# New orders of work on all engines, new PSUM banks and other casts by chunk in a graph network kernel

**Profiler page.** The page is one execution under the profiler, slowest core; times in us unless marked ns, Lnnn a source line. Parts: engine busy times, 40 slices in busy tenths (PEclk is TensorE's granted clock), DMA queues, the critical chain, the costliest instruction groups (busy, mean ns, idle before and its releaser), DMA issues.

```text
span 57.5 us, 1152 instructions; the slowest of 8 cores (56.6 to 57.5 us)
## 1 busy us (share of the span) xinstructions
PE 51.9 (90%) x395; PEld 47.3 (82%) x395; DVE 43.8 (76%) x132; ACT 32.8 (57%) x67; POOL 30.9 (54%) x35
## 2 busy tenths in 40 slices
PE   1999769999999995999999999999999999999900
PEld 0343548989999993999999999999999999889900
DVE  2039849999944999999595999999999898355630
ACT  4403244264929976643967997979979880343000
POOL 4004600580099599998999897699666000005300
DMA  0596999988300000000000000000000000001584
GB/s 0 130 335 101 228 279 324 316 215 221 136 11 0 6 0 0 0 0 0 0 0 0 0 0 17 0 0 0 0 0 0 0 0 0 0 11 54 201 321 153
DMA packets 3029, 4.40 MB, mean 77 GB/s; under 512 B 336, under 2 KB 1488, under 8 KB 3024
## 3 DMA queue, kind: packets, MB, share of 16 engines
q1 hardware_dynamic: 3024, 4.33, 26.1%
HBM read 3.28 MB, written 1.05 MB: 75 GB/s over the span
## 4 chain that ended last, share of the span: by engine, by line
PE 72%; DMA 10%; DVE 8%; SPq 2%; issue 2%; ACT 1%; DVEq 0%
PE psum L616 60%; DMA aT<-in_adjT 10%; PE psum L705 5%; PE psum L656 4%; PE psum L739 3%; DVE feat_hi L510 3%; DVE wv_lo L446 2%; SPq L237 1%; DVE feat_lo L501 1%; ACT feat_hi L369 1%; DVE x_pair L578 1%; SPq L240 1%; DVE feat_hi L523 1%; DVE wv_hi L442 1%; DVE aT_rstd L493 1%
## 5 line engine op out<-in xcount | busy, mean ns | idle before, releaser
L304 POOL TENSOR_TENSOR rstd<-mv,minus_half 128x2 f32<-128x2 f32 x8 | 6.5, 818 | 8.8 <-DVE mv L467 8.8
L458 DVE BATCH_NORM_STATS2 stats<-x_pair 128x6 f32<-128x256 f32 x16 | 6.0, 417 | 2.7 <-DMA x_pair<-in_x 2.6
L350 ACT ACTIVATE h<-x_pair,shift,rstd 128x256 f32<-128x256 f32 x12 | 6.6, 596 | 0.8 <-DVE shift L474 0.8
L323 POOL TENSOR_TENSOR feat_lo<-feat,feat_hi 128x512 fp32r<-128x512 f32 x4 | 5.7, 1413 | 1.2 <-DVE feat_hi L523 1.1
L616 PE MATMUL psum<-w_hi,feat_hi 128*128 128x256 f32 x32 | 5.5, 293 | 0.7 <-DVE feat_hi L510 0.7
L314 POOL TENSOR_TENSOR x_pair<-x_pair,b_all 128x512 f32<-128x512 f32 x4 | 6.1, 1513 | 0.0
L628 PE MATMUL psum<-zeros 128*128 128x512 bf16 x12 | 4.7, 577 | 1.2 <-DVE zeros L434 1.2
L337 POOL TENSOR_TENSOR x_pair<-x_pair,agg 128x512 f32<-128x512 f32 x1 | 1.3, 1293 | 8.3 <-ACT agg L422 8.3
L376 ACT ACTIVATE feat<-psum,first 128x256 f32<-128x256 f32 x8 | 3.4, 471 | 3.4 <-PE psum L616 3.4
L616 PE MATMUL psum<-w_hi,feat_lo 128*128 128x256 f32 x32 | 5.2, 286 | 0.0
L616 PEld LDWEIGHTS psum<-w_hi,feat_hi 128*128 128x128 f32 x32 | 4.4, 191 | 1.0 <-DVE feat_hi L510 0.9
(11 more groups left out here) (99 smaller groups left out, 155.0 us busy)
## 6 DMA issues: line engine op xcount, KB each, us to landing
x_pair<-in_x SPq DMA_DIRECT2D x4, 256.0 KB, 4.8
w_raw<-in_w SPq DMA_DIRECT2D x3, 256.0 KB, 6.0
qk<-in_qkT SPq DMA_DIRECT2D x2, 256.0 KB, 7.8
out<-x_pair SPq DMA_DIRECT2D x4, 128.0 KB, 1.9
out<-x_pair SPq DMA_DIRECT2D x2, 256.0 KB, 2.1
aT<-in_adjT SPq DMA_DIRECT2D x3, 128.0 KB, 6.3
wv_raw<-in_wv SPq DMA_DIRECT2D x1, 256.0 KB, 7.5
first<-in_first SPq DMA_DIRECT2D x1, 134.0 KB, 3.7
```

Source lines behind the costliest of these rows:

```text
L304: pool.tensor_tensor(rstd[p][:], mv[p][:, :, 1], minus_half[:], ALU.pow).then_inc(rstd_made[layer], 1)
L323: pool.tensor_tensor(feat_lo[p][:], feat[p][:], feat_hi[p][:].bitcast(F32), ALU.subtract).then_inc(o2_lo_made, 1)
L350: nc.scalar.activation(dst[p][:, g], x_pair[p][:, g], ACT.Relu, bias=shift[p][:, g:g + 1], scale=rstd[p][:, g:g + 1]).then_inc(made, 1)
L458: last = nc.vector.bn_stats(stats[p][:, g, 0:6], x_pair[p][:, g, :])
```

**Old kernel.**

| What | Value |
|---|---|
| median of 3 runs | 60.11 us (59.43, 60.11, 63.63) |
| the profiled execution | 59.37 us |
| its span, slowest core | 57.5 us (56.6 to 57.5 over the cores) |
| TensorE busy | 51.9 us, 90% |
| VectorE busy | 43.8 us, 76% |
| ScalarE busy | 32.8 us, 57% |
| GpSimd busy | 30.9 us, 54% |

**Reference program.**

```python
h = max(layernorm(x), 0)
y = relu(adj @ (h @ W1) + b1)
y = relu(adj @ (y @ W2) + b2)
x = x + adj @ (y @ W3) + b3
h = max(layernorm(x), 0)
q, k = split(h @ Wqk);  v = h @ Wv
w = sum(q * (adj @ (k * mask))) * mask / sqrt(256)
out = x + softmax(w over the 128 nodes)[:, None] * v
# x (64,128,256), adj (64,128,128), W (256,256), Wqk (256,512), all f32
```

**Modification.** The instructions and the engines they run on stay. The order lists of all four compute engines are rearranged, the PSUM banks are assigned anew, the last two results and their stores change places, and the casts that run in two halves are now o1 of pair 1 and o2 of pair 3 (before: o1 of pairs 0 and 1).

```diff
--- before.py
+++ after.py
@@ -25,7 +25,7 @@
 EPS = 1e-5
 BANKS = 8
 EARLY_PAIRS = 1
-BY_CHUNK = {"o1": (0, 1), "o2": ()}
+BY_CHUNK = {"o1": (1,), "o2": (3,)}
 T_BY_GRAPH = (2,)
 UNSCALED = (0, 1)
 MASKED_ON_POOL = (3,)
@@ -39,32 +39,33 @@
 
 
 STORE_ORDER = """
-graph:4 pair:1 graph:5 pair:0 graph:6 graph:7
+graph:4 pair:1 graph:5 pair:0 graph:7 graph:6
 """
 SP_ORDER = """
 x:0 x:1 first:0 adj:1 weight:w1 weight:w2 x:3 adj:3 weight:w3 x:2 adj:2 qk:0 qk:1 b3:0 weight:wv
 """
 PE_ORDER = """
-warm:12 zT:0/0 zT:1/1 o1:0/2 o1:1/3 s2:0/4 s2:1/5 o2:0/6 zT:3/7 o2:1/0 o1:3/1 zT:2/2 s3:0/3 s2:3/4 x1:0/5 o1:2/7
-o2:3/6 s3:1/1 s2:2/3 x1:1/0 s3:3/2 o2:2/4 m:0/5 h2T:0/7 x1:3/6 agg:0/1 m:1 s3:2/3 h2T:1/0 agg:1/4 x1:2/2 h2T:3/6 t:0/7
-t:1/3 t:3/5 h2T:2/1 agg:3/2 agg:2/4 tg:4/0 tg:5/6 v:4/3 turn_w:0/2 v:3/7 v:0/1 turn_p:0/2 v:1/4 v:2/5 v:5/0 v:6/6 v:7/2
+warm:12 zT:0/2 zT:1/4 o1:0/3 o1:1/1 s2:0/0 s2:1/4 zT:3/7 o2:0/5 o2:1/4 o1:3/2 zT:2/6 s3:0/3 s2:3/0 x1:0/3 o1:2/5
+o2:3/0 s3:1/6 s2:2/3 x1:1/4 s3:3/6 o2:2/3 m:0/5 h2T:0/7 x1:3/1 agg:0/4 m:1 s3:2/2 h2T:1/0 agg:1/1 x1:2/3 h2T:3/6 t:0/1
+t:1/4 t:3/2 h2T:2/5 agg:3/3 agg:2/1 tg:4/6 tg:5/3 v:4/4 turn_w:0/5 v:0/6 v:3/3 turn_p:0/7 v:1/5 v:2/1 v:5/7 v:7/4
+v:6/6
 """
 ACT_ORDER = """
-center:0 zT_hi:0 zT_hi:1 o1:0 o1:1 s2:0 h:3 s2:1 zT_hi:3 o2:0 h:2 o1:3 zT_hi:2 s3_hi:0 o2:1 qk_hi:0 s2:3 o1:2 o2:3
-qk_hi:1 s3_hi:1 s2:2 h2:0 h2m_hi:0 s3_hi:3 o2:2 h2:1 h2m_hi:1 m_hi:0 h2T_hi:0 s3_hi:2 h2:3 agg:0 h2T_hi:1 h2m_hi:3
-agg:1 h2T_hi:3 h2:2 h2m_hi:2 h2T_hi:2 agg:3 agg:2 exp:0 p_col:0 scale_v:0
+center:0 zT_hi:0 zT_hi:1 o1:0 o1:1 h:3 s2:0 s2:1 zT_hi:3 o2:0 h:2 qk_hi:0 o1:3 zT_hi:2 o2:1 s3_hi:0 s2:3 o1:2 o2:3
+qk_hi:1 s3_hi:1 s2:2 h2:0 h2m_hi:0 s3_hi:3 o2:2 h2:1 h2m_hi:1 m_hi:0 h2T_hi:0 s3_hi:2 h2:3 agg:1 h2T_hi:1 agg:0
+h2m_hi:3 h2T_hi:3 h2:2 h2m_hi:2 h2T_hi:2 agg:3 agg:2 exp:0 p_col:0 scale_v:0
 """
 DVE_ORDER = """
-stats1:0 aggr1:0 minus_mean:0 stats1:1 aggr1:1 scale_aT:0 center:1 scale_aT:1 w_hi:w1 w_lo:w1 zT_lo:0 w_hi:w2 zT_lo:1 stats1:3 aggr1:3 o1_hi:0 o1_lo:0
-o1_hi:1 o1_lo:1 shift1:3 stats1:2 aggr1:2 aT_hi:0 w_hi:w3 shift1:2 zT_lo:3 aT_hi:1 o2_hi:0 w_hi:wv w_lo:wv o1_hi:3
-o1_lo:3 s3_lo:0 zT_lo:2 o2_hi:1 x1:0 stats2:0 aT_hi:3 aggr2:0 o1_hi:2 o2_hi:3 o1_lo:2 s3_lo:1 shift2:0 x1:1 stats2:1
-aggr2:1 aT_hi:2 h2m_lo:0 s3_lo:3 shift2:1 o2_hi:2 x1:3 stats2:3 aggr2:3 h2m_lo:1 h2T_lo:0 shift2:3 s3_lo:2 m_lo:0 x1:2
-stats2:2 aggr2:2 h2T_lo:1 weigh:0 shift2:2 h2T_lo:3 weigh:2 weigh:3 weigh:1 h2m_lo:2 h2T_lo:2 weigh:6 weigh:7 weigh:4 weigh:5 least:0 p_row:0
-out:3 out:4 out:2 out:5 out:6 out:7
+stats1:0 aggr1:0 minus_mean:0 stats1:1 aggr1:1 scale_aT:0 center:1 scale_aT:1 w_hi:w1 w_lo:w1 zT_lo:0 w_hi:w2 zT_lo:1
+stats1:3 o1_hi:0 aggr1:3 o1_lo:0 o1_hi:1 shift1:3 o1_lo:1 stats1:2 aggr1:2 aT_hi:0 w_hi:w3 w_hi:wv shift1:2 zT_lo:3
+o2_hi:0 aT_hi:1 w_lo:wv o1_hi:3 o1_lo:3 zT_lo:2 s3_lo:0 o2_hi:1 x1:0 aT_hi:3 stats2:0 aggr2:0 o1_hi:2 o2_hi:3 o1_lo:2
+shift2:0 s3_lo:1 x1:1 stats2:1 aggr2:1 aT_hi:2 h2m_lo:0 s3_lo:3 shift2:1 o2_hi:2 x1:3 stats2:3 aggr2:3 h2m_lo:1
+h2T_lo:0 shift2:3 s3_lo:2 m_lo:0 x1:2 stats2:2 aggr2:2 h2T_lo:1 weigh:0 shift2:2 h2T_lo:3 weigh:3 weigh:2 weigh:1
+h2m_lo:2 h2T_lo:2 weigh:7 weigh:6 weigh:4 weigh:5 least:0 p_row:0 out:3 out:4 out:2 out:5 out:7 out:6
 """
 POOL_ORDER = """
-pow1:0 pow1:1 w_lo:w2 pow1:3 pow1:2 w_lo:w3 aT_lo:0 o2_lo:0 add_b3:0 aT_lo:1 add_b3:1 qk_lo:0 minus_mask:0 o2_lo:1
-pow2:0 o2_lo:3 aT_lo:3 add_b3:3 pow2:1 qk_lo:1 o2_lo:2 pow2:3 aT_lo:2 add_b3:2 h2m:3 pow2:2 h2m_lo:3 add_v:0
+pow1:0 pow1:1 w_lo:w2 pow1:3 pow1:2 aT_lo:0 w_lo:w3 o2_lo:0 aT_lo:1 add_b3:0 add_b3:1 qk_lo:0 o2_lo:1 pow2:0 o2_lo:3
+aT_lo:3 add_b3:3 pow2:1 qk_lo:1 o2_lo:2 aT_lo:2 pow2:3 add_b3:2 h2m:3 minus_mask:0 pow2:2 h2m_lo:3 add_v:0
 """
```

**Estimate beforehand.** TensorE was taken to bound the kernel, busy 51.9 of 57.5 us. The terms -0.69 + 0.15 + 0.1 were given as -0.45 us, so 59.75 - 0.45 = 59.3 us, range 58.7 to 60.1.

**After the run.** Slower: a run takes 1.0% more time than it did.

The changed kernel takes 60.30 us, the median of 20 runs, against 59.78 us for the kernel before. The ratio is 1.010, 95% interval 1.0066 to 1.0135: slower by 0.6 us (0.0101 x 59.78), a change within 2%, where 59.3 us had been forecast. The ratio compares the undisturbed runs alone (three of the 20 took 62.2 to 63.5 us), so it is not exactly 60.30 / 59.78. The profiled execution took 59.96 us, with a span of 58.2 us on its slowest core.

What follows compares the result with a forecast made beforehand.

Steps and rivals of the forecast that it cites:

- t of pair 0: On TensorE, moving t of pair 0 onto the bank of agg of pair 1 was to cost about 0.1 us.
- The long wait closes: TensorE's wait ahead of s2 of pair 3, for that pair's rounded o1, was to vanish: -0.69 us.
- Everything after 23 us slides forward: TensorE has no gap after 23 us, so the summed -0.45 us was to carry through to the end.
- o1 of pair 0 and 1: On VectorE, the low half of o1 of pair 1 was to end near 14.95 us: about +0.15 us.
- The last two outputs: At the end of the kernel, the last two outputs only swap places: 0 us.
- The rival named: Low half of o1 of pair 3 behind the b3 addition stalls s2, x1 slips: 60.6 us; no own chance.

**Why the prediction was wrong.**

**The main cause.** The forecast was 0.45 us faster (the terms add up to 0.44), at 59.3 us; the kernel became 0.6 us slower, at 60.30 us. The change took one wait of 0.69 us away from TensorE, which has no slack from its first product with W1 to its last with Wv, and gave it four new ones: 0.18 us at s2 of pair 0, 0.37 us at the last pass of s2 of pair 3, 0.55 us at x1 of pair 0 and 0.25 us at t of pair 0. Measured from the cast of W1, TensorE had gained 0.69 us at s2 of pair 3, and 2.8 us later, at x1 of pair 0, it was 0.37 us behind. At its last product it was 0.70 us behind, and the kernel is slower by 0.6 us. With x1 of pair 0 in an empty bank, t of pair 0 back in its old bank and o1 of pair 0 cast in two halves again, and all orders left new, the stretch (from VectorE's cast of W1 to the end of TensorE's last product, mean of the eight cores) came down from 47.04 to 46.22 us, where the kernel before has 46.25, and the time to 0.998 of the kernel before.

**The long wait closes: right.** I said that the rounded o1 of pair 3 would be ready at about 21.6 us, ahead of TensorE at about 22.1 us, and 0.69 us would be saved. It was ready at 21.44 us and TensorE took it at 21.71 us without a wait. Two details were off. Counted from start to start of TensorE's passes the old wait had cost 0.85 us and not 0.69, so the gain was larger than I said. And of the two reasons I gave for the old 1.50 us cast only the addition of b3 made it long: in the kernel before with those additions cut to 8 of 256 columns it took 0.44 us, right behind the same low half of Wv.

**"Everything after 23 us slides forward": the step that failed.** I carried the gain at s2 of pair 3 through to the end, since the old trace has no gap of TensorE behind it. That took an engine without gaps in the old trace for one that would have none when it comes earlier. Two inputs came too late for it, and the lead was gone at x1 of pair 0. The low half of o1 of pair 3 held the last pass of s2 by 0.37 us, since VectorE made it while GpSimd added b3: 1.67 us. With that addition cut to 8 of 256 columns it took 0.69 us and the wait was gone. And x1 of pair 0 waited 0.55 us, which the sum did not have at all.

**The wait of x1, missed.** Two small edits meet there. VectorE's list now makes the low half of zT of pair 2 (0.68 us) ahead of the low half of s3 of pair 0, and x1 of pair 0 lies in the bank of s3 of pair 0, so that its first four matmuls, which do not use that half, must wait until VectorE has read the bank. With x1 in an empty bank the stretch was 0.49 us shorter; with the two steps on VectorE put back it was 0.29 us shorter. The wait is gone in both; the second lost 0.2 us again at s2 of pair 2, since one cast on VectorE took 1.55 us beside GpSimd where the first had 0.41 us. I had read the new banks only for products whose wait they would move.

**o1 of pair 0 and 1, wrong place.** I charged 0.15 us to the low half of o1 of pair 1, although my own figures, 14.95 us for a pass at 14.90 us, made it 0.05. It ended at 14.43 us for a pass at 14.79 us and cost nothing. The cost of about that size, 0.21 us, came at s2 of pair 0, where the cast in one piece gives its signal later than the first of two halves did.

**t of pair 0, right in kind, undersized.** I had 0.1 us for the bank it shares with agg of pair 1; it cost 0.25 us (0.61 us from the transpose's start in place of 0.36).

**The last two outputs: right.** I charged nothing for their exchange. From TensorE's last product to the issue of the last store nothing differs.

**The rival named.** The prediction named a way to the slower side, the low half of o1 of pair 3 behind the b3 addition and x1 of pair 0 slipping, at 60.6 us. It gave it no chance of its own: 60.6 us is 1.4% above 59.75 us, so the 4% for slower by over 2% did not cover it, and it lay above the range, which ended at 60.1 us. The first half was the right mechanism (0.37 us). That x1 slipped was right too, but not only for that reason: with the additions cut short 0.24 of its 0.55 us remained, and with the additions left long the empty bank lifted the wait. The shared bank was a part that the rival did not have. What was wrong was to leave it out of the sum, although the old trace showed its price: the cast of the same tile at 1.50 us beside the same addition.

**The root.** From 18 to 24 us VectorE and GpSimd work side by side and hold each other up. Where both kernels are freed of the two long additions, the old wait goes as well: the kernel before then has a stretch of 45.21 us and the changed one, with its bank and cast repairs, 45.33 us (45.22 us without the one core that waited 1.3 us for Wv). In these runs the new orders gain nothing over the old ones once that contention is out. The Trainium skill, on the page "SBUF — State Buffer", section "Who interferes with whom", says that GpSimd shares a pair of ports with VectorE, that a VectorE instruction with two inputs in SBUF contends with a GpSimd instruction that reads SBUF, and that the one that issues second waits for the first to end. The trace agrees: the low half with both inputs in SBUF took 1.67 us beside the addition, and the one right behind it, with one input in PSUM, 0.68 us beside the second addition.

**What to carry to other kernels.**

When a step on the saturated engine moves earlier, list every input of the next few steps with its ready time, and every bank's last reader, before the saving is carried through to the end. Price an instruction of VectorE by what GpSimd does at its new place, and from a row where both were busy: the same 0.43 us cast took 1.53 us a little later. A shared accumulator bank is free only if the next product would have waited for that reader anyway.

**What the runs showed of the hardware that was not expected.**

- A near tie falls one way or the other. In the kernel before, in the changed one and in the three runs that put banks, casts or the low half of s3 back, the cast of o2 of pair 1 and GpSimd's low half of Wqk start within 0.03 us of each other. Either the cast took 0.41 us and GpSimd 1.56 to 1.58 us, or the cast took 1.54 to 1.57 us and GpSimd 1.28 to 1.30 us. VectorE won on seven of eight cores of the kernel before and on none of the changed one. The recorded starts do not tell who wins: with GpSimd 0.01 us ahead both outcomes occur.
- Delays of this kind chain. Moving one cast by 2.9 us (from 7.7 to 10.6 us after the cast of W1), into GpSimd's working time, lengthened it from 0.43 to 1.53 us and the next cast from 0.92 to 1.49 us, and the kernel went from 1.010 to 1.038 of the time before.
- The transfer of Wv landed so that a cast at about 15 us found it on five cores of the changed kernel and waited 0.4 to 1.1 us on the other three. Their stretches were 47.11 to 47.16 us, those of the five 46.95 to 47.09 us.
